# A twelve-block transformer on one core: three chunks of the next norm moved beside the end of a stage, a one-product router, and a store per chunk

### Which function is being tuned?

```python
def _L1_ffn_ref(x, W_fc, W_proj):            # "spike", applied to layernorm(x), twice
    y = (relu(x @ W_fc.T) ** 2) @ W_proj.T
    def step(mem, _):
        reset = spike_fn(mem - 1.0)          # spike_fn(u) = (u > 0)
        mem_new = 0.9 * mem + y - reset
        return (mem_new, spike_fn(mem_new - 1.0))
    _, spks = lax.scan(step, zeros_like(y), None, length=5)
    return sum(spks, axis=0) / 5

def _L3_ffn_ref(x, ...):                     # twice: l3_attend, then l3_experts
    n1 = _ln(x, ln1_g, ln1_b)
    mha_probs = softmax(mean(n1, axis=1) @ mha_rw + mha_rb)      # router, 2 members
    ... # two members of 16-head attention over n1, head width 8, weighted by mha_probs
    x = x + einsum('bmtd,bm->btd', mha_out, mha_probs)
    n2 = _ln(x, ln2_g, ln2_b)
    ffn_probs = softmax(mean(n2, axis=1) @ ffn_rw + ffn_rb)      # router, 8 experts
    topk_p, topk_i = top_k(ffn_probs, 2)
    topk_p = topk_p / sum(topk_p, axis=-1, keepdims=True)
    h = gelu(einsum('btd,bkdf->bktf', n2, fw1[topk_i]))
    eo = einsum('bktf,bkfd->bktd', h, fw2[topk_i])
    return x + einsum('bktd,bk->btd', eo, topk_p)

x = ... ; x = x + 0.5 * _L1_ffn_ref(ln(x)) ; x = x + _L1_attn_ref(ln(x)) ; x = x + 0.5 * _L1_ffn_ref(ln(x))
x = x + 0.5 * _L2_ffn_ref(ln(x)) ; x = x + _L2_attn_ref(ln(x)) ; x = x + 0.5 * _L2_ffn_ref(ln(x))
x = x + 0.5 * _L3_ffn_ref(ln(x)) ; x = x + _L3_attn_ref(ln(x)) ; x = x + 0.5 * _L3_ffn_ref(ln(x))
```

### What was edited?

- In the head stages the squares, means, inverses and multiplications of the next norm's first three chunks move to later steps, behind the last exponentials; they get PSUM banks of their own, and the walk has two steps more.
- The spiking stage does the same for the stage behind it: three chunks of the next norm run beside its last two chunks, with the multiplications between its last spiking steps on VectorE. `L1Attend` and `L2Ffn` then start with chunk 3 alone.
- The router multiplies the token means by the router's weights on VectorE and sums over features by one product with the mean matrix, instead of one product for each expert with the weights copied 128 wide.
- In the expert stage the chosen rows are worked out first, for both choices at once; the renormalized gates follow behind the first three copies of weights.
- The third unit's projection, bias and split move two steps back, behind the first scores; in `L3Attend` the first projection and its bias move ahead of the second norm's chunks 2 and 1.
- Each chunk of the result is stored as soon as its two sequences are merged.

```diff
 class Spike(Stage):
+    def follow(self, stage):
+        if stage.takes_norm:
+            self.next, stage.ahead = stage, True
+            stage.norm.centers, stage.norm.means = (0, 1, 2, 6), (3, 4, 5, 3)
+
+    def norm_tensor(self, eng, c, i):
+        if self.next is None:
+            return
+        n = self.next.norm
+        for x, at in enumerate(((1, 4), (2, 4), (3, 2))):
+            if (c, i) == at:
+                self.wait_ge(eng, self.relued, 4 * NCHUNK)
+                self.wait_ge(eng, self.copied, NCHUNK)
+                self.wait_ge(eng, self.added, x + 1)
+                n.center(x)
+        for x, at in enumerate(((2, 1), (3, 1), (3, 3))):
+            if (c, i) == at:
+                n.mean(eng, x)
 # tensor(): norm_tensor(eng, 1, 4) ahead of the last two counts, and in count():
+            if c >= 2:
+                self.norm_tensor(eng, c, i)
 # scalar(), at the end:
+        if self.next is not None:
+            for c in range(3):
+                self.next.norm.square(eng, c)
+                self.next.norm.invert(eng, c)
 # vector(), in the spiking steps i = 1..4 of chunk c:
+                if c == NCHUNK - 1 and self.next is not None:
+                    if i == 1:
+                        self.add(eng, c - 1)
+                    else:
+                        self.next.norm.finish(eng, ch, i - 2)

 class SmallHeads(Stage):
-    NORM_CENTERS, NORM_MEANS, NORM_INVERTS, NORM_FINISHES = (4, 6, 12), (8, 10, 14), (9, 11, 15), (10, 12, 16)
+    NORM_CENTERS, NORM_SQUARES, NORM_MEANS, NORM_INVERTS, NORM_FINISHES = (4, 6, 12), (25, 29, 30), (29, 38, 41), (31, 42, 44), (40, 44, 45)
-            stage.norm.centers, stage.norm.means = (0, 1, 0, 6), (5, 5, 5, 7)
+            stage.norm.centers, stage.norm.means = (0, 1, 5, 6), (2, 3, 4, 7)
-            if i == 0 and self.is_unit(u) and u >= 2:
+            if i == (2 if u == 2 else 0) and self.is_unit(u) and u >= 2:
...
-                n = self.next.norm
-                self.wait_ge(eng, n.logged, c)
-                n.mean(eng, c)
+                self.wait_ge(eng, self.exped, HEADS * U)
+                self.next.norm.mean(eng, c)

 # L1Attend, L2Ffn: with self.ahead only center(3), square(3), mean(3), invert(3), finish(3) are left

 class Router:
-        for i in range(self.e):
-            m = k.mm(k.ps[:, 7, i * BATCH:(i + 1) * BATCH], self.rep[:, i, :], self.mean)
-        m.then_inc(self.summed.sem, 1)
+        k.mm(k.ps[:, 7, 0:self.e * BATCH], k.K("mean"), self.rep).then_inc(self.summed.sem, 1)
-        V.tensor_scalar(self.mean, self.mean, 1.0 / SEQ, None, ALU.mult)
-        V.tensor_copy(self.rep[:, 0:e, :], k.wp("L3m", "rw")[:, self.lo:self.lo + e].unsqueeze(2).to_broadcast([P, e, P])).then_inc(self.meaned.sem, 1)
+        ch.did(V.tensor_scalar(self.mean, self.mean, float(P) / SEQ, None, ALU.mult))
+        ch.wait_ge()
+        V.tensor_tensor(self.rep.rearrange("p (b e) -> p b e", e=e), self.mean.unsqueeze(2).to_broadcast([P, BATCH, e]),
+                        k.wp("L3m", "rw")[:, self.lo:self.lo + e].unsqueeze(1).to_broadcast([P, BATCH, e]), ALU.mult).then_inc(self.meaned.sem, 1)

 # L3Attend: project(0) now stands behind f.mean(3), bias(0) behind f.invert(2)

 class L3Experts(Stage):
 # vector(): sum_tokens of chunks 0 to 2 moved here from the end of the head stage, and
-        # mask by rank, sum, reciprocal, multiply (4 operations), then for each choice and each of rows and gates
-        # a masked product and a sum (8 operations), then a scaling
+        for x in range(TOP_K):
+            t = V.scalar_tensor_tensor(pick[:, x], rv, float(x), k.K("expert_row").unsqueeze(1).to_broadcast([P, BATCH, E]), ALU.is_equal, ALU.mult)
+        ch.did(t)
+        ch.wait_ge()
+        ch.did(V.tensor_reduce(self.rowf.rearrange("p (x b) -> p x b", x=TOP_K), pick, AXX, ALU.add))
         V.tensor_copy(self.row_no, self.rowf).then_inc(self.rows_ready.sem, 1)
         for n in range(AHEAD):
             self.pick_expert(eng, n)
+        # gates: two masked products, one sum, an addition, a reciprocal, a multiplication
 # sync():
+        if self.is_last:
+            for c in range(NCHUNK):
+                self.wait_ge(eng, self.merged, PER * (c + 1))
+                eng.dma_start(self.k.out[:, chunk(c)], self.k.X[:, chunk(c)]).then_inc(self.k.stored, 16)
```

More of the change, by code:

```diff
@@ L1067 @@
 class Spike(Stage):
-    takes_norm = True
+    takes_norm, next = True, None
     def __init__(self, k):
@@ L1107, in tensor @@
             m.then_inc(self.down.sem, 1)
+        self.norm_tensor(eng, 1, 4)
         self.count(eng, NCHUNK - 2)
         self.count(eng, NCHUNK - 1)
+    def follow(self, stage):
[15 more added lines that the diff above has]
+                n.mean(eng, x)
     def count(self, eng, c):
@@ L1160, in vector @@
                     ch.did(V.scalar_tensor_tensor(u, mem, BETA, y, ALU.mult, ALU.subtract))
-            if c:
+                if c == NCHUNK - 1 and self.next is not None:
[3 more added lines that the diff above has]
+                        self.next.norm.finish(eng, ch, i - 2)
+            if c and (c < NCHUNK - 1 or self.next is None):
                 self.add(eng, c - 1)
         self.add(eng, NCHUNK - 1)
-    def normed_ahead(self, eng, ch):
-        pass
     def add(self, eng, c):
@@ L1229, in steps @@
     def steps(self):
-        for s in range(-2 * HEADS, HEADS * (self.units + 2) + 12):
+        for s in range(-2 * HEADS, HEADS * (self.units + 2) + 14):
             yield s, s // HEADS, s % HEADS
@@ L1384, in heads_tensor @@
                 self.wait_ge(eng, self.added, PER * (c + 1))
-                self.wait_ge(eng, n.done, c - 1)
                 n.center(c)
@@ L1431, in heads_scalar @@
                 S.activation(self.raw, ps[:, 6, :], ACT.Copy).then_inc(self.raw_copied.sem, 1)
-            c = self.norm_at(s, self.NORM_CENTERS)
+            c = self.norm_at(s, self.NORM_SQUARES)
             if c is not None:
@@ L1471, in heads_vector @@
                 self.next.norm.finish(eng, ch, c)
-                if c == 2:
-                    self.wait_ge(eng, self.shifted, HEADS * (self.units - 1))
-                    self.next.normed_ahead(eng, ch)
     def wait_overlaid(self, eng):
@@ L1502, in heads_gpsimd @@
             u = k + 2
-            if i == 0 and self.is_unit(u):
+            if i == (2 if u == 2 else 0) and self.is_unit(u):
                 qk = self.qk[u % 2]
@@ L1583 @@
 class L1Attend(SmallHeads):
+    takes_norm = True
     def __init__(self, k):
@@ L1589, in tensor @@
         n = self.norm
[L1590 to L1594, removed]
+        if not self.ahead:
+            n.center(0)
+            n.center(1)
+            n.mean(eng, 0)
+            n.center(2)
+            n.mean(eng, 1)
         n.center(3)
@@ L1598, in tensor @@
         self.project(eng, 0)
-        n.mean(eng, 2)
+        if not self.ahead:
+            n.mean(eng, 2)
         n.mean(eng, 3)
@@ L1606, in scalar @@
         n = self.norm
[L1607 to L1612, removed]
+        if not self.ahead:
+            self.k.nc.scalar.preload_act_table_set("natural_log_exp_and_others")
+            n.square(eng, 0)
+            n.square(eng, 1)
+            n.invert(eng, 0)
+            n.square(eng, 2)
+            n.invert(eng, 1)
         n.square(eng, 3)
         self.bias(eng, 0)
-        n.invert(eng, 2)
+        if not self.ahead:
+            n.invert(eng, 2)
         n.invert(eng, 3)
@@ L1620, in vector @@
     def vector(self, eng, ch):
-        self.norm.vector(eng, ch)
+        if self.ahead:
+            self.norm.finish(eng, ch, 3)
+        else:
+            self.norm.vector(eng, ch)
         self.norm.wait_done(eng, 3)
@@ L1661, in tensor @@
             eng.wait_ge(k.loaded["low"], 16)
+        if self.ahead:
+            self.norm.center(3)
         mm(ps[:, 7, 0:P], k.K("ident"), k.wp("L2", "fT"), stop=False)
         mm(ps[:, 7, 0:P], k.low[:, 0:P], k.low[:, P:2 * P], start=False).then_inc(self.folded.sem, 1)
+        if self.ahead:
+            self.norm.mean(eng, 3)
         self.wait_ge(eng, self.fold_copied, 1)
-        self.norm.tensor(eng)
+        if not self.ahead:
+            self.norm.tensor(eng)
         for c in range(NCHUNK):
@@ L1671, in scalar @@
         k, ps, S = self.k, self.k.ps, self.k.nc.scalar
+        if self.ahead:
+            self.norm.square(eng, 3)
         ch.did(S.mul(self.half_b, k.C("L2_b"), 0.5))
@@ L1674, in scalar @@
         S.activation(self.wf, ps[:, 7, 0:P], ACT.Copy).then_inc(self.fold_copied.sem, 1)
-        self.norm.scalar(eng)
+        if self.ahead:
+            self.norm.invert(eng, 3)
+        else:
+            self.norm.scalar(eng)
         ch.wait_ge()
@@ L2056, in vector @@
         ch.wait_ge()
-        V.tensor_scalar(self.mean, self.mean, 1.0 / SEQ, None, ALU.mult)
-        V.tensor_copy(self.rep[:, 0:e, :], k.wp("L3m", "rw")[:, self.lo:self.lo + e].unsqueeze(2).to_broadcast([P, e, P])).then_inc(self.meaned.sem, 1)
```

(56 more changed lines are left out.)

### What did one profiled run look like?

One profiled execution on the slowest core, in us unless ns is written; L12 is line 12 of the kernel. 1 busy time (PEld: TensorE's weight loads), 2 busy tenths in 40 slices (PEclk: granted clock), 3 DMA queues, 4 the chain that ended last, 5 costly groups with the idle time before them and its releaser, 6 DMA issues.

```text
span 2031.0 us, 36909 instructions
## 1 busy us (share of the span) xinstructions
PE 1694.6 (83%) x13694; PEld 893.4 (44%) x13696; DVE 1304.0 (64%) x2619; ACT 1154.6 (57%) x2713; POOL 579.0 (29%) x727
## 2 busy tenths in 40 slices
PE   6997889798898989889587866879999677999976
PEld 2555355543455435543243322334554352455535
DVE  4875577545776577655576558457788355788745
ACT  3665356553555545555266554456887535488872
POOL 2542155201553055400364004223232001332200
PEclk8999999999999999999689977987999788699998
DMA  4000000000000000000351000024442101544300
GB/s 180 17 18 6 6 17 17 7 0 1 17 17 12 0 17 12 17 1 0 72 102 28 0 0 0 1 55 94 100 94 59 43 1 23 104 97 98 79 28 37
DMA packets 55016, 75.01 MB, mean 37 GB/s; under 512 B 5748, under 2 KB 38740, under 8 KB 54328
## 3 DMA queue, kind: packets, MB, share of 16 engines
q1 hardware_dynamic: 54840, 72.66, 15.8%
HBM read 46.39 MB, written 16.88 MB: 31 GB/s over the span
## 4 chain that ended last, share of the span: by engine, by line
PE 60%; DVE 15%; ACT 12%; issue 7%; POOL 4%; DMA 2%; SPq 0%; DVEq 0%; POOLq 0%; ACTq 0%
PE ps L195 55%; ACT arena L631 4%; DVE arena L1454 3%; ACT arena L1425 2%; PE ps L521 2%; DVE arena L702 2%; DVE arena L746 1%; ACT arena L268 1%; ACT arena L270 1%; PE ps L616 1%; PE ps L1333 1%; DVE arena L1463 1%; ACT arena L263 1%; DVE arena L1156 1%; DMA arena<-arena 1%
## 5 line engine op out<-in xcount | busy, mean ns | idle before, releaser
L195 PE MATMUL ps<-arena 32*64 32x128 f32 (+10 forms) x10192 | 709.8, 314 | 103.0 <-ACT arena L1425 24.6
L195 PEld LDWEIGHTS ps<-arena 128*18 128x18 f32 (+6 forms) x10192 | 404.8, 127 | 407.6 <-issue 123.5
L1454 DVE TENSOR_REDUCE arena<-ps 128x2 f32<-128x512 f32 x512 | 322.3, 686 | 90.1 <-PE ps L195 88.2
L1425 ACT ACTIVATE arena<-ps 128x512 f32<-128x512 f32 (+1 forms) x640 | 333.7, 575 | 71.3 <-PE ps L195 62.4
L195 PE MATMUL ps<-arena,w_L0f 128*128 128x512 f32 (+3 forms) x800 | 328.7, 543 | 16.9 <-DVEq L2427 9.3
L631 ACT ACTIVATE arena<-ps,arena 128x128 f32<-128x128 f32 x512 | 226.2, 460 | 134.8 <-DVE arena L748 134.8
L195 PE MATMUL ps<-arena,const 128*128 128x512 f32 (+1 forms) x528 | 186.8, 664 | 60.4 <-DVE arena L1915 22.1
L195 PEld LDWEIGHTS ps<-arena,w_L0f 128*128 128x128 f32 (+2 forms) x800 | 142.0, 192 | 142.6 <-issue 103.2
L828 POOL TENSOR_TENSOR arena<-arena 128x512 f32<-128x512 f32 x128 | 133.0, 1045 | 241.3 <-DVE arena L726 241.3
L702 DVE TENSOR_TENSOR arena<-ps,arena 128x1024 f32<-128x1024 f32 x128 | 152.5, 1206 | 10.5 <-PE ps L195 8.3
L642 ACT ACTIVATE arena<-ps 128x512 f32<-128x512 f32 x128 | 76.8, 600 | 95.2 <-DVE arena L702 92.5
(11 more groups left out here) (229 smaller groups left out, 2141.6 us busy)
## 6 DMA issues: line engine op xcount, KB each, us to landing
scratch<-arena SPq DMA_DIRECT2D x40, 384.0 KB, 2.8
arena<-scratch SPq DMA_DIRECT2D x80, 192.0 KB
arena<-scratch SPq DMA_DIRECT2D x80, 128.0 KB
arena<-arena SPq DMA_DIRECT2D x64, 128.0 KB, 2.3
arena<-scratch SPq DMA_DIRECT2D x80, 88.0 KB
arena<-in_experts SPq DMA_DIRECT2D x16, 256.0 KB, 4.1
w_L0f<-in_L0f SPq DMA_DIRECT2D x2, 1557.0 KB, 12.2
arena<-arena SPq DMA_DIRECT2D x80, 12.0 KB
```

Of the source, the lines that this page charges most:

```text
L195: return self.nc.tensor.matmul(o, lhsT, rhs, start=start, stop=stop, skip_group_check=True)
L1425: S.activation(self.pt[g % 4][:, e, 0:both], ps[:, self.shifted_bank(2 * g + e), 0:both], ACT.Exp, scale=self.scale).then_inc(self.exped.s ...
L1454: o = V.tensor_reduce(mx, ps[:, self.score_bank(s), :].rearrange("p (t s) -> p t s", t=2), AXX, ALU.max)
```

### What were the times without the change?

| | before |
|---|---|
| median of 3 runs | 2031.61 us (2028.7 to 2034.38) |
| profiled execution's own time | 2032.69 us |
| its span | 2031.0 us |
| granted TensorE clock, mean | 0.924 |
| TensorE (PE) busy | 1694.6 us, 83% |
| VectorE (DVE) busy | 1304.0 us, 64% |
| ScalarE (ACT) busy | 1154.6 us, 57% |
| GpSimd (POOL) busy | 579.0 us, 29% |
| chain that ended last | PE 60%, DVE 15%, ACT 12%, issue 7%, POOL 4%, DMA 2% |

### What did the forecast say?

No engine was taken as saturated where the change acts: chains of short steps at barriers, ScalarE nearly full only at head-stage ends. Terms 11.5 + 2 + 6.5 + 7.5 + 4 = 31.5 us gave about 2000 us, 1991 to 2011 in 8 of 10 cases.

### What happened to the run time?

Change in run time: -1.6%.

| | before | after |
|---|---|---|
| median | 2032.99 us (2028.7 to 2042.14, 4 runs) | 2003.41 us (1995.29 to 2004.85, 4 runs) |
| after / before | | 0.9841, 95% interval 0.9815 to 0.9866 |
| span of the profiled execution | 2031.0 us | 2003.0 us |
| granted TensorE clock, mean | 0.924 | 0.931 |

The account below looks back on a forecast made before the run.

Parts of the forecast that it names:

- Router and choice: Two expert stages: shorter router saves 3.4 us, fewer VectorE operations 2.4, gates about 1 us late; together 11.5 us.
- Store per chunk: End of kernel: the 4.6 us store loses three of its four chunks from the path, 2 us.
- Ends of the head stages: Three head-stage ends: about 4.5 us won where ScalarE is nearly full, about 2.3 given back; net 2.2 each, 6.5 together.
- Spiking stages: Two spiking stages: VectorE steps about 2.7 us longer, net gain 3 us before `L1Attend` and 4.5 with `L2Ffn`.
- Starts of the two-member stages: `L3Attend` starts sooner because the third projection, 2.08 us on TensorE, stands behind the first scores: 2 us, twice.
- The way to slower: Strongest case for a slower kernel: unhidden norm work, less TensorE clock and later stacking, ending near 2040 us; slower 0.03.
- The unhidden work at the stage ends: Part of the slower case: moved norm work not hidden at any of five stage ends, 2.5 us each, 12.5.
- The third unit's later projection: Part of the slower case: the third unit's later stacking holds up the maxima's transfer in three stages; no separate size.
- The lower clock: Part of the slower case: TensorE, waiting more in the head stages, is granted less clock there, 10 us.
- That a higher clock made the gain: Rival in the router experiment: higher TensorE clock made the gain, removed steps hidden; time within 3 us of 2003; no chance given.

### Why was the prediction right, and where terms of it were off?

The prediction was 2000 us, from a sum of 31.5 us over five kinds of place; the change measured 29.6 us (2032.99 to 2003.41 us, ratio 0.9841, 0.9815 to 0.9866). The main cause of the outcome is that the change takes short steps off chains in which the engines wait for one another around the barriers. Three groups of such steps carry nearly all of it: the router and the choice of experts (11.0 us between the two traces), the norm chunks handed over by the spiking stages (8.4 us net) and the norm work taken from among the last exponentials of the head stages (5.6 us in the two larger ones, 7.0 against the changed kernel with the old steps). With each put back alone the kernel took 2011.5, 2010.0 and 2011.9 us, that is 8.1, 6.6 and 8.5 us more. That the total came out within 2 us of the forecast is in part luck: differences of up to 2 us in stretches that the change does not touch cancelled out, and so did terms that were off in both directions.

**Router and choice, 11.5 us forecast: right in size.** The forecast took 3.4 us for eight small products (sixteen rows of the trace) turned into one and 2.4 for fewer VectorE operations, in each of two stages. From the scaling of the means to the addition of the bias it was 3.2 us less (4.50 to 1.27; the one product took 0.66 us where the forecast had 0.4), from the sum of ranks to the first expert matmul 2.6 less (5.50 to 2.93), and both differences are the same in the other expert stage. The Trainium skill's page "VectorE: DVE Perf Modes", in the section on the TRN2 errata, gives a measured fixed term of about 150 cycles at 0.96 GHz for an operation; by that 64 elements cost an estimated 0.22 us, and the trace agrees (0.22 to 0.23 us). So the number of such operations is what counts. The later gates cost nothing, as forecast: from the first copy of weights to the end of the stage it was 31.67 and 30.88 us and became 31.01 and 31.03. The two stages gave 7.1 and 4.0 us in place of 5.8 each, and there the reason is the clock. The way from the barrier to the scaling of the means, the norm of the last chunk, went from 8.5 to 7.2 us in the first stage and from 6.6 to 8.4 in the second. Its centering product took 2.08 us (1.2 GHz) before and 1.12 (2.4 GHz) afterwards in the first stage, and the other way round in the second.

**Store per chunk, 2 us forecast: right.** Last residual to end went from 4.62 to 2.46 us, and it stayed at 2.5 in every other kernel that had this part; no run put the single store back alone. The Trainium skill's page "DMA: Bandwidth & Descriptors", in the section "Anatomy of one DMA", fits a transfer issued from GpSimd by about 2.0 us fixed and the bytes over 436 GB/s; from that a chunk of 256 KB costs an estimated 2.6 us and all four 4.4. The stores here are issued from the sync engine's queue, and the trace agrees to about 0.2 us (2.46 and 4.62).

**Ends of the head stages, 6.5 us forecast: right in mechanism, too small in size.** The forecast had 4.5 us won among the exponentials of each stage and 2.3 given back behind them. In the larger stages 4.6 were won and 1.0 and 2.5 given back, 5.6 us net where the forecast had 4.4. With the old steps put back alone the kernel took 8.5 us more, 7.0 of it in these two stages. In the one-member stage the changed kernel's profile even shows 1.9 us more from the last score to the barrier (30.8 to 32.7). That is the granted clock, 0.74 and 0.77 in that execution: the same instructions took 28.2 us at 0.91 and 1.00 in two other kernels with the same steps, 2.6 less than before.

**Spiking stages, 7.5 us forecast: right.** Three multiplications between the last spiking steps lengthened each stage by 2.2 to 2.3 us on VectorE, the engine that bounds it (2.7 forecast). `L2Ffn` became 7.5 us shorter (7 forecast). Ahead of the attention stage the first exponential came 5.3 us sooner behind the spiking stage's end (5.7 forecast). With this part undone 8.9 us came back in these stretches, and 6.6 us by the medians.

**Starts of the two-member stages, 4 us forecast: not settled.** The forecast moved the third unit's projection, 2 us on TensorE, behind the first scores and counted the earlier first score in full. The first maximum did come earlier, by 4.0 and 2.8 us against the changed kernel with the old order, which is more than forecast. How much of that reaches the last score is less clear. Between the traces before and after it is 4.1 us over both stages; against the changed kernel with the old order it is 2.3, and that kernel took only 1.0 us more by the medians. By the means of two profiles with the old order and four with the new one it is 3.9. Among the four alone the same stretches differ by 2.0 and 2.1 us from one kernel to another, with the clock, and the intervals of the totals are wider than the term. What takes part of the gain back, TensorE at the lower clock or the transfers behind the first scores, stays open.

**The way to slower** that the forecast named had three parts. The unhidden work at the stage ends did come, at about the size that the sum already held. The third unit's later projection cost at most 0.9 us in the one-member stage, by the first exponential; in the two-member stages the first maximum came earlier all the same. The lower clock came in places, as told above, and not on the whole: the mean was 0.924 before and 0.931 after.

**That a higher clock made the gain** was the rival. As the whole cause it falls: with the old router and choice put back the kernel took 2009.3 us at a mean clock of 0.933, while the changed kernel took 2003.4 us at 0.930, and there were 11.8 us more between the barriers and the first copies of weights. Part of the rise of the mean is also worth no time, as it lies in the spiking steps, which VectorE bounds. The first of these stretches grew from 32.7 to 34.9 us while its granted clock rose from 0.92 to 1.00, with VectorE busy for 31.4 and 33.0 us.

As a part of the cause it is not ruled out. Executions of the kernel before took 2028.3 us at a mean clock of 0.927 and 2040.9 at 0.917, 1.3 us for each 0.001; by an estimate from that, the rise from 0.924 to 0.931 would be worth up to 9 of the 29.6 us.

### What carries over to other kernels?

Around a barrier, count the operations on the chain and not their elements: with 0.2 us for a small VectorE operation, ten fewer and eight small matrix products turned into one are worth 5.8 us a time. Work that must be done anyway belongs where its engine waits for others: three chunks of norm work, 1.9 us each on ScalarE, cost 4.6 us among exponentials that fill ScalarE, and 1.0 and 2.5 us behind them. An earlier start of a long pipelined stage is counted only as far as its last step moves. A term of 1 to 4 us is judged from the length of its own stretch at equal clock and over several profiles, not from the total.

### What did the runs show of the chip?

The same instructions of the one-member stage's end took 28.2 us in two kernels and 32.7 and 32.2 in two others, with granted clocks of 0.91 and 1.00 against 0.74 to 0.80 and 0.77, though none of the four differed from the others there. Such a difference of 4.5 us is as large as a part of this change, and it is one of the reasons why the span of the profile with the old router and choice was only 4.6 us over the changed kernel's where the stretches of that part say 11.8. What sets it was not found; the stage runs a little earlier or later in each of these kernels.

The idle time of TensorE just before does not tell the level either. At the start of the expert stages a product with 3.0 to 3.1 us of idle time ahead of it took 1.12 or 1.13 us in five cases and 1.95 to 2.08 us in three; with 0.62 us ahead of it, it took 1.12 us in one case and 2.07 or 2.08 us in three.

TensorE can also be nearly full and stay at the lower level. In the first two-member stage of the changed kernel, from 1355 to 1368 us, it was busy for 12.28 of 13.00 us, and the granted clock was 0.50 over the whole stretch.
